# Block-diagonal keys times values: one 128 by 128 product against four 32 by 32 tiles

## What was changed

Each 128 by 128 product of `states` becomes four products of 32 by 32, on the diagonal: 32 columns of keys as the weights, the same 32 columns of values as the moving side, and the output in partitions `at` to `at + 32`. The other blocks of those two PSUM banks are set to zero once, before the first step.

```diff
+        GROUP = 32
+
         def stage3(block):
...
                     for k in range(2):
                         for t in range(TPU):
-                            last = pe.matmul(pb[4 + g][:, k * C:(k + 1) * C], qkp[g][:, t, (k + 1) * C:(k + 2) * C],
-                                             vv[g][:, t, k * C:(k + 1) * C], start=(t == 0), stop=(t == TPU - 1))
+                            for at in range(0, C, GROUP):
+                                last = pe.matmul(pb[4 + g][at:at + GROUP, k * C + at:k * C + at + GROUP],
+                                                 qkp[g][:, t, (k + 1) * C + at:(k + 1) * C + at + GROUP],
+                                                 vv[g][:, t, k * C + at:k * C + at + GROUP],
+                                                 start=(t == 0), stop=(t == TPU - 1))
                     last.then_inc(s["states"], 1)
...
+                for g in range(2):
+                    dve.memset(pb[4 + g][:, 0:2 * C], 0.0)
                 for b in (ca[1], end[1], base[:, :], pages[:, :], ci[1][:, :]):
                     dve.memset(b, 0)
                 dve.drain()
```

## The computation

```python
q = x + x @ Wq.T + bq
ks = x[None] + jnp.einsum('bnc,kdc->kbnd', x, Wk) + bk[:, None, None, :]
vs = x[None] + jnp.einsum('bnc,kdc->kbnd', x, Wv) + bv[:, None, None, :]
...
q = _kernel(q)          # silu(x) + 0.5
ks = _kernel(ks)
q = q / (jnp.linalg.norm(q, axis=-1, keepdims=True) + 1e-06)
ks = ks / (jnp.linalg.norm(ks, axis=-1, keepdims=True) + 1e-06)
...
states = jnp.einsum('kbhnd,kbhne->kbhde', ks, vs)
state = jnp.prod(states, axis=0)
out = jnp.einsum('bhnd,bhde->bhne', q.astype(jnp.float32), state)
```

## Where the time went without the edit

| | before |
|---|---|
| median of 3 runs | 1305.53 us (1304.55 to 1309.97) |
| profiled execution, its own time | 1305.24 us |
| its span | 1303.5 us |
| TensorE busy (PE) | 1137.5 us, 87%, 8336 matmul records |
| TensorE weight loads (PEld) | 941.9 us, 72% |
| VectorE (DVE) | 925.2 us, 71% |
| ScalarE (ACT) | 822.1 us, 63% |
| GpSimd (POOL) | 650.1 us, 50% |
| mean granted TensorE clock | 0.965 |

### Its profile

The page is one execution under the profiler, slowest core; times in us unless marked ns, Lnnn a source line. Parts: engine busy times, 40 slices in busy tenths (PEclk is TensorE's granted clock), DMA queues, the critical chain, the costliest instruction groups (busy, mean ns, idle before and its releaser), DMA issues. The chain is left out here.

```text
span 1303.5 us, 25986 instructions
## 1 busy us (share of the span) xinstructions
PE 1137.5 (87%) x8336; PEld 941.9 (72%) x8336; DVE 925.2 (71%) x3336; ACT 822.1 (63%) x1981; POOL 650.1 (50%) x1153
## 2 busy tenths in 40 slices
PE   5999999989989999999999668899889885887783
PEld 3888887777777777777777546677677675887772
DVE  4888887776767677777776468888888873655552
ACT  4687785655647575757666447787787764554541
POOL 5787763112143455555555325655655532554545
PEclk9999999999999999999999979999999997998987
DMA  4544442313121122222122134445434323455541
GB/s 157 189 137 137 141 141 90 116 59 117 59 80 39 37 50 38 50 37 51 36 51 38 11 110 123 127 138 155 131 125 139 134 81 133 160 162 164 167 146 52
DMA packets 131734, 133.82 MB, mean 103 GB/s; under 512 B 17654, under 2 KB 110685, under 8 KB 131600
## 3 DMA queue, kind: packets, MB, share of 16 engines
q1 hardware_dynamic: 116176, 103.25, 25.4%
q0 software_dynamic: 14848, 26.77, 7.9%
q10 hardware_dynamic: 576, 2.15, 0.5%
HBM read 67.89 MB, written 62.13 MB: 100 GB/s over the span
## 5 line engine op out<-in xcount | busy, mean ns | idle before, releaser
L605 PE MATMUL ps<-W,big 128*128 128x128 f32 x1024 | 139.8, 280 | 0.0
L1146 DVE TENSOR_REDUCE nmx<-ps 128x2 f32<-128x512 f32 x128 | 82.2, 684 | 75.0 <-PE ps L618 71.9
L605 PEld LDWEIGHTS ps<-W,big 128*128 128x128 f32 x1024 | 124.9, 191 | 12.5 <-issue 10.3
L595 PE MATMUL ps<-big,W 128*128 128x256 f32 x512 | 128.8, 390 | 0.7 <-ACT big L880 0.7
L887 ACT ACTIVATE pr<-ps,nmx 128x256 f32<-128x256 f32 x256 | 117.9, 474 | 8.3 <-DVE nmx L1146 6.5
L2297 POOL DMA_INDIRECT out<-X,io x96 | 95.6, 996 | 32.4 <-issue 32.4
L1154 DVE COPY pT<-ps 128x512 f32<-128x512 f32 x128 | 85.4, 687 | 26.2 <-PE ps L627 24.8
L433 POOL DMA_INDIRECT ffn<-big,sidx x64 | 92.4, 1444 | 22.8 <-issue 22.8
L875 ACT ACTIVATE big<-ps,BHS 128x256 f32<-128x256 f32 x256 | 101.4, 497 | 1.0 <-PE ps L595 1.0
L880 ACT ACTIVATE big<-ps,COL 128x256 f32<-128x256 f32 x64 | 36.2, 565 | 103.6 <-PE ps L587 103.6
L595 PEld LDWEIGHTS ps<-big,W 128*128 128x128 f32 x512 | 90.0, 193 | 14.9 <-ACT big L880 6.8
(11 more groups left out here) (304 smaller groups left out, 3286.5 us busy)
## 6 DMA issues: line engine op xcount, KB each, us to landing
srt<-big SPq DMA_DIRECT2D x16, 1584.0 KB
X<-srt SPq DMA_DIRECT2D x24, 800.0 KB
big<-we SPq DMA_DIRECT2D x16, 768.0 KB, 7.5
big<-we SPq DMA_DIRECT2D x16, 384.0 KB, 3.9
X<-srt SPq DMA_DIRECT2D x24, 256.0 KB
big<-x SPq DMA_DIRECT2D x32, 128.0 KB, 2.6
xw<-X SPq DMA_DIRECT2D x32, 128.0 KB, 2.0
ffn<-big SPq DMA_DIRECT2D x32, 128.0 KB, 2.5
```

The costliest lines, as they stand in the source:

```text
L595: last = pe.matmul(pb[2 * g + half][:, f % 2 * S:(f % 2 + 1) * S], W0[:, p // HALF, 512 + f * P:512 + (f + 1) * P], zT2[:, g, :], start=Tr ...
L605: last = pe.matmul(pb[4 + g][:, t * C:(t + 1) * C], hT[:, g, f, t * P:(t + 1) * P], W0[:, p // HALF, 1024 + f * C:1024 + (f + 1) * C], sta ...
L1146: last = dve.tensor_reduce(nmx[:, g, h * TPU:(h + 1) * TPU], pb[2 * g + h].rearrange("p (t k) -> p t k", t=TPU), X_AXIS, ALU.max, negate=True)
```

## Expected

The prediction took the joint stage to be bound by a chain of waits between VectorE and TensorE, without the changed line. Adding 0 in steady steps, 0.6 us at the start and perhaps 1 us at the edges, it gave 1306.5 us, range 1301 to 1319.

## Measured

Change in run time: +1.4%.

The changed kernel is slower: 1322.97 us median (1317.12 to 1329.05, 9 runs) against 1305.04 us (1302.50 to 1309.97, 10 runs) for the kernel before in the same sessions. The ratio is 1.0136, 95% interval 1.0113 to 1.0158. The profiled execution took 1316.59 us, its span is 1314.8 us and its mean granted clock 0.942 in place of 0.965.

A forecast was written before the change was run, and what follows sets the result against it.

The forecast's parts named there:

- the slow case: In the changed line, 0.06 us per weight load and matmul makes a call 1.9 us: 1322 us in all; slower had 0.27.
- The memsets: Two memsets, once ahead of the first step, estimated at 0.3 us each, adding 0.6 us at the start.
- time won in the changed line: In the joint steps, time won in keys-times-values only lengthens TensorE's wait for the one-hot, 0.5 us on average.
- The step that failed: In all 16 joint steps TensorE waits for the one-hot behind the changed line, so the change adds 0 in steady steps.
- A term that was mis-sized: A call of the changed line: 32 records at 0.027 us, staying near 0.9 to 1.2 us against 1.06 us before.
- 0, 0.6 and 1 us: Terms of the sum: 0 on the chain in steady steps, 0.6 us at the start, perhaps 1 us at the edges.

## Review

### Why the prediction was wrong

**What was right.** The records are not costly: the feared price of 0.06 us for a pair of weight load and matmul, which gave 1322 us as the slow case, did not come. That 1322.97 us was measured is a coincidence of numbers. The memsets cost nothing that shows: the two take 0.5 us and the first one-hot stands at 768.0 us, 1.3 us earlier than before. And time won in the changed line did first lengthen a wait, as was said: the idle time behind the first call grew from 0.53 to 1.03 us.

**The step that failed.** The prediction said: TensorE waits for VectorE's one-hot (the 0/1 table of each token's expert) behind the changed line in all 16 steps, so time won in the products only lengthens waits, and the sum is 0 in the steady steps. It took the longer waits for free. With less work between them the granted clock of TensorE falls from 1.00 to 0.50, in the changed kernel in 12 places between 770 us and the last one-hot, for about 3.4 us each, and what then runs slowly is on the chain. At 968.0 to 971.3 us the attention of the first sequence took 1.06 us in place of 0.61, the first large projection 1.66 us in place of 1.02, and TensorE reached the one-hot too late to wait for it. Ahead of the fall it had idled for 1.03, 0.72 and 0.45 us, between 964.5 and 968.0 us; before the change the same places had 0.53 and 0.72 us and none, and the clock stayed at 1.00. A step went from 19.25 us (288.8 over 15) to 20.2 us (303.0 over 15), 14.2 us in all over the middle steps.

**A term that was mis-sized, and mattered.** The prediction put a call at 0.9 to 1.2 us, from 32 records at 0.027 us, so hardly shorter than before; it took 0.46 us by its records, against 1.06 us. With two useless full products ahead of the tiles a call takes 1.00 us, in the predicted range, and there the clock fell once and the kernel lost 0.3%. So a call of the predicted length hardly moves the clock or the time; the real one was less than half as long as the old.

The fall of the clock can also be read under the Trainium skill's page "TensorE: Matmul & The Clock Gate", in the section "Why this matters for your kernels", which warns of throughput drops from idle gaps of TensorE in the middle of a kernel. This trace agrees in kind only: the clock falls behind gaps. The gaps here are 1.03 us and less, shorter than the one that the page warns of, and the measurement decides. The length of a single gap does not tell the two kernels apart either: the one before idled for 1.53 us at once, ahead of the one-hot at 962.00 us, and its clock stayed at 1.00.

**What shows that it is the clock, and the lighter work.** The kernel before with half of its full products left out has no tiles, no more records and nothing new: only less to do. Its clock fell in 10 places, a step went to 19.9 us, and it took 1312.84 us against 1303.39 us for the kernel before on the same chip, ratio 1.0080 (1.0048 to 1.0112). The changed kernel with two useless full products ahead of the tiles in each call has all that the change brought, and its clock fell in one place: 1306.64 us, ratio 1.0029 (1.0001 to 1.0057), in place of 1.0136. With four useless full products behind the tiles the clock did not fall there at all, and the ratio was 1.0022 (1.0000 to 1.0044): more work than either kernel, and faster than the change by about 1.1%. With tiles of 64 columns the clock fell in 10 places and the ratio was 1.0062.

The table has the places and stretches from one profiled execution of each kernel; the last one-hot and the matmul that makes the table for the next stage end the two stretches.

| kernel | places where the clock is 0.50, 770 us to the last one-hot | first to last one-hot, us | last one-hot to table, us | ratio to before |
|---|---|---|---|---|
| before | 0 | 288.8 | 25.7 | 1 |
| changed | 12 | 303.0 | 31.6 | 1.0136 |
| half of the full products, no tiles | 10 | 298.8 | 29.1 | 1.0080 |
| tiles of 64 columns | 10 | 298.6 | 28.4 | 1.0062 |
| changed, one full product behind | 9 | 299.3 | 28.8 | 1.0105 |
| changed, two full products ahead | 1 | 292.0 | 30.4 | 1.0029 |
| changed, four full products behind | 0 | 291.4 | 30.5 | 1.0022 |
| changed, four full products ahead | 10 | 336.6 | 30.3 | 1.0348 |

Over the middle steps the rows with 9 to 10 places are 9.8 to 10.5 us above the kernel before, about 1 us for each place, whether they have tiles or not. The last row is apart: it has a wait of its own, told below.

The clock does not rest on single profiles. Its mean over the span, in every execution measured, is 0.956 to 0.970 for the kernel before (37 executions beside these kernels) and 0.956 to 0.965 for the changed one with two full products ahead or four behind. It is 0.935 to 0.944 for the changed kernel, 0.942 to 0.953 for half of the full products, 0.942 to 0.954 for tiles of 64 columns and 0.946 to 0.951 with one full product behind; with four ahead, where VectorE waits as well, it is 0.950 to 0.954.

This is the main cause: the fall of the clock in a lightened step stands for an estimated 10 to 12 us of the 18 us. The estimate comes from the middle steps: 10.0 us with half of the full products and no tiles, and 14.2 us less the 3.2 and 2.6 us that are left when useless products hold the clock up. The medians give the wider bounds, 9.4 us for the lighter work alone and some 14 to 15 us that the useless products give back. No run moves the clock without changing TensorE's work, so the two are shown together and not apart.

**The smaller part.** In the changed kernel the signal by which TensorE tells VectorE that the states are there comes late in the last three steps, 2.3 to 2.8 us after the last tile's record for the second sequence. In the middle steps VectorE has no wait for it. One wait of the last steps, of the changed kernel:

```profile
1050.70 0.29 DVE L1835 TENSOR_TENSOR qk<-ps,CST 128x128 f32<-128x128 f32 x1 [0.65 <-remote]
```

VectorE's waits on the changed product come to 3.1 us (0.2 us before), 1.2 us of them ahead of the last one-hot, and the stretch from the last one-hot to the table is 5.9 us longer, against 3.4 us with half of the full products and no tiles. So the late signals can stand for a few of the 18 us. The kernels with two full products ahead and with four behind have them too, 3.3 and 3.5 us of waits, and lose 3.3 and 2.8 us in all; that this is the reason is likely and not shown. With four full products ahead of the tiles the signal for the second sequence came 2.63 to 2.79 us late in 12 of the 16 steps, VectorE waited for it, and that kernel lost 46 us. How the 18 us divide exactly is not settled: with one full product behind the tiles, to carry the signal, the clock still fell but the signals stayed late (1320.34 us against 1307.63 us for the kernel before on that chip), and the stage behind the joint one varies by several microseconds from profile to profile.

**The range.** The sum itself is a little off: 0, 0.6 and 1 us on top of 1305.53 us make 1307.1 us, not 1306.5. The range, 1301 to 1319 us, named one way to be slower, the price of a record, and ended below that way's own 1322 us. It had no term for the clock, though the trace of the kernel before could have raised the question: its clock stood at 1.00 through a stage with a wait in every step, and nothing in the profile said how much less work it would bear.

### What to carry to other kernels

Where TensorE runs at full clock between regular waits, work taken from it off the critical path may not be free to take, as here: check the granted clock of that stage in windows of 1 us before and after, and put a term for a fall into the sum. Before making products smaller, try the cheap test of leaving part of them out; here it showed a loss of 0.8% without any of the new form. If a change lightens TensorE in such a stage and the time goes up, useless full matmuls in the gap test whether the clock is the cause. Read the waits again after adding them: here four of them behind the tiles cost 3 us and four ahead of the tiles 46 us.

### What the runs showed of the hardware

Tiles of 32 columns: 32 f32 records of 128 by 32 weights and 32 moving columns ran in 0.46 us, the last starting about 0.26 us after the first (968.94 to 969.20 us in the kernel with four full products ahead), some 0.008 us apart. The Trainium skill's page "TensorEngine Tiling (Array Packing)", in "Performance Considerations", has an overhead of about 60 cycles for each matmul; by that estimate 32 records would take 0.8 us at 2.4 GHz. The records here come closer together, and the measurement decides, as far as records tell it.

They may not tell all. After tiles of 32 columns the signal of a call came 0.05 us behind the last record at best, about 1.0 us behind for the first sequence of each middle step of the changed kernel, and 2.65 us behind for the second with four full products ahead. With four full products ahead, the signals of the three groups of matmuls behind the tiles came out in a row with it, within 0.15 us, though by their records these had ended 1.8 to 2.3 us earlier. Without tiles it was 0.01 us throughout, also across idle times of 1.33 us. With the four full products moved behind the tiles it was 0.01 us again in the middle steps, and the time was 1310 us in place of 1349. What holds such a signal back, and whether the tiles' records end too early, these runs leave open. The Trainium skill's page "TensorE: Matmul & The Clock Gate", in "The cost: per-tile semaphore tail", has a tail of 25 ns plus 4.7 ns a tile plus 26.3 ns an increment, an estimate of 0.2 us for 32 tiles and one increment; the changed kernel lies on both sides of it.
